# The attention output's product in three float32r passes in a fused AdaLN block

### What does this kernel compute?

```python
h = layernorm(x) * (1 + ca) + sa
q = elu(h @ Wq + bq) + 1            # 16 heads of 16
k = elu(h @ Wk + bk) + 1
v = h @ Wv + bv
kv = einsum('bhnd,bhne->bhde', k, v)
out = einsum('bhnd,bhde->bhne', q, kv)
out = out / (einsum('bhnd,bhd->bhn', q, k.sum(axis=2)) + 1e-6)
x = x + ga * (out @ Wo + bo)
h = layernorm(x) * (1 + cb) + sb
hidden = h @ W1 + b1
act = relu(hidden + phase * w_im * sin(theta + 0.1 * hidden) * 0.1)
x = x + gb * (act @ W2 + b2)
```

### What does the change do?

`qT` becomes two float32r tiles: ScalarE's copy out of PSUM writes `qT_hi`, and a new VectorE operation `qT_low` subtracts it from the PSUM bank to give `qT_lo`, twice per group. `mg` is likewise split by VectorE, once per batch, into `mg_hi` and `mg_lo`. The product calls `passes`. To make room, `nt` moves into the weights' staging tile and `kvx`, `ksr` and `mg` share one tile.

```diff
             def copy_qT(J, ch, banks=Q):
                 act.wait_ge(tr_q, 2 * J + ch + 1)
-                act.activation(qT[:, ch, :], banks[ch][:, :], ACT.Copy).then_inc(qT_s, 1)
+                act.activation(qT_hi[:, ch, :], banks[ch][:, :], ACT.Copy).then_inc(qT_hi_s, 1)
...
                 dve.tensor_tensor(mg[:, :].rearrange("p (h n) -> p h n", h=DC),
                                   KV[:, :].rearrange("p (h n) -> p h n", h=DC),
-                                  ga_b[:, :].unsqueeze(1).broadcast_to([P, DC, D]), ALU.mult).then_inc(mg_s, 1)
+                                  ga_b[:, :].unsqueeze(1).broadcast_to([P, DC, D]), ALU.mult).then_inc(mg_f, 1)
+                dve.wait_ge(mg_f, b + 1)
+                dve.tensor_copy(mg_hi[:, :], mg[:, :]).then_inc(mg_hi_s, 1)
+                dve.wait_ge(mg_hi_s, b + 1)
+                dve.tensor_tensor(mg_lo[:, :], mg[:, :], mg_hi[:, :].bitcast(F32), ALU.subtract).then_inc(mg_s, 1)
+
+            def qT_low(J, ch, banks=Q):
+
+                dve.wait_ge(qT_hi_s, 2 * J + ch + 1)
+                dve.tensor_tensor(qT_lo[:, ch, :], banks[ch][:, :], qT_hi[:, ch, :].bitcast(F32),
+                                  ALU.subtract).then_inc(qT_lo_s, 1)
...
                     if f == 0 and do_kv:
                         positive_part(H - 1, 3, b + LEAD - 1 if g == 0 else b + LEAD, 1 - g)
+                    if f == late and do_b:
+                        qT_low(J, 0)
+                        qT_low(J, 1)
                     if f == 2 + late and do_b:
                         add_x(J, 0, bj, gj)
...
-                    pe.wait_ge(qT_s, 2 * J + 2)
+                    pe.wait_ge(qT_lo_s, 2 * J + 2)
...
-                        last = pe.matmul(o[:, t * D:(t + 1) * D], qT[:, k, sl], mg[:, k * D:(k + 1) * D],
-                                         start=False, stop=t == 1 and k == DC - 1)
+                        last = passes(o[:, t * D:(t + 1) * D], (qT_hi[:, k, sl], qT_lo[:, k, sl]),
+                                      (mg_hi[:, k * D:(k + 1) * D], mg_lo[:, k * D:(k + 1) * D]),
+                                      False, t == 1 and k == DC - 1)
```

More of the change, by code:

```diff
@@ L107, in adaln_block @@
         kvm = sb("kvm", [P, DC, P])
-        kvx = sb("kvx", [P, DC, P])
-        ksr = sb("ksr", [P, DC, P])
+        kv_tmp = sb("kv_tmp", [P, 2, DC, P])
         kvT_ks = sb("kvT_ks", [P, 2 * D])
-        mg = sb("mg", [P, 2 * D])
+        mg_hi, mg_lo = sb("mg_hi", [P, 2 * D], F32R), sb("mg_lo", [P, 2 * D], F32R)
         qp = sb("qp", [P, TPG, D])
@@ L116, in adaln_block @@
         rno = sb("rno", [P, TPG * NH])
-        qT = sb("qT", [P, DC, N])
+        qT_hi, qT_lo = sb("qT_hi", [P, DC, N], F32R), sb("qT_lo", [P, DC, N], F32R)
         st_b = sb("st_b", [P, TPG, 6])
@@ L126, in adaln_block @@
         wk = sb("wk", [P, 4, N])
-        nt = sb("nt", [P, 2, N])
+        nt = stage[:, 0:2 * N].rearrange("p (a n) -> p a n", a=2)
         a_hi, a_lo = sb("a_hi", [P, 2, N], F32R), sb("a_lo", [P, 2, N], F32R)
@@ L152, in adaln_block @@
         g8, neg8, mag8, go8 = wk[0:BATCH, 0, :], wk[0:BATCH, 1, :], wk[0:BATCH, 2, :], wk[0:BATCH, 3, 0:2 * D]
-        qk8 = nt[0:BATCH, 0, :]
+        qk8 = er[0:BATCH, 0, :]
         b2f = qp[0:2, 0:2, :].rearrange("p t d -> p (t d)")
-        c8, th_rows = nt[0:BATCH, 1, 0:D], nt[0:4 * FC, 1, D:D + P]
+        c8, th_rows = er[0:BATCH, 1, 0:D], er[0:4 * FC, 1, D:D + P]
         b2h = qk_rows[:, 1, :]
+        kvx, ksr = kv_tmp[:, 0, :, :], kv_tmp[:, 1, :, :]
+        mg = kv_tmp[:, :, :, :].rearrange("p a h e -> p (a h e)")
         stage_qkv = stage[:, 0:DC * QKV].rearrange("p (k n) -> p k n", k=DC)
@@ L187, in adaln_block @@
             sem(n) for n in ("qk_mm", "v_mm", "relu_s", "qpos_s", "kpos_s", "exp_s", "q_s", "k_s", "v_s", "kv_mm"))
-        kv_rd, kv_ev, prep_tr, prep_cp, m_mm, mg_s = (
-            sem(n) for n in ("kv_rd", "kv_ev", "prep_tr", "prep_cp", "m_mm", "mg_s"))
+        kv_rd, kv_ev, prep_tr, prep_cp, m_mm, mg_f, mg_s = (
+            sem(n) for n in ("kv_rd", "kv_ev", "prep_tr", "prep_cp", "m_mm", "mg_f", "mg_s"))
         q_mul, n_sum, n_eps, n_rec, q_sc = (sem(n) for n in ("q_mul", "n_sum", "n_eps", "n_rec", "q_sc"))
-        tr_q, qT_s, o_mm, x1_s = (sem(n) for n in ("tr_q", "qT_s", "o_mm", "x1_s"))
+        tr_q, qT_hi_s, qT_lo_s, mg_hi_s, o_mm, x1_s = (
+            sem(n) for n in ("tr_q", "qT_hi_s", "qT_lo_s", "mg_hi_s", "o_mm", "x1_s"))
         curb_s, stat_b, aggr_b, ve_b_s, rs_b_s, xn_b_s = (
@@ L923, in _ @@
                 else:
+                    qT_low(0, 0, U)
+                    qT_low(0, 1, U)
                     add_x(0, 0, 0, 0, Y)
@@ L1241, in _ @@
                     m_products(0)
-            pe.wait_ge(qT_s, 2)
+            pe.wait_ge(qT_lo_s, 2)
             transpose_h(0, U)
```

### What did one profiled run look like?

How to read it: one execution, slowest core, us unless ns; L and a number is a source line. 1 busy time by engine, 2 the same in 40 slices (tenths; PEclk the granted TensorE clock), 3 DMA queues, 4 the chain that set the end, 5 groups by cost and what they waited for, 6 DMA issues and landing times. The chain is left out here.

```text
span 858.4 us, 13453 instructions
## 1 busy us (share of the span) xinstructions
PE 762.5 (89%) x4267; PEld 619.7 (72%) x4267; DVE 640.7 (75%) x1231; ACT 422.1 (49%) x682; POOL 557.5 (65%) x579
## 2 busy tenths in 40 slices
PE   6999698999798998989889997989989888888884
PEld 4767476877677876877768776877868777776764
DVE  4846775887969787697969788697868958676653
ACT  1434363656346464645536464454646553444442
POOL 2134365686667786576757776577856866778574
PEclk9989998999999998999999998999999999999999
DMA  4340000000200001000200002000000000000000
GB/s 174 120 150 13 0 1 1 13 26 1 81 7 32 1 15 64 12 25 0 80 0 12 25 0 80 12 25 0 31 0 12 24 1 32 2 24 7 25 26 24
DMA packets 9908, 25.26 MB, mean 29 GB/s; under 512 B 1026, under 2 KB 6222, under 8 KB 8852
## 3 DMA queue, kind: packets, MB, share of 16 engines
q1 hardware_dynamic: 9740, 24.81, 8.0%
q10 hardware_dynamic: 136, 0.05, 0.0%
HBM read 16.38 MB, written 8.48 MB: 29 GB/s over the span
## 5 line engine op out<-in xcount | busy, mean ns | idle before, releaser
L413 POOL TENSOR_TENSOR wk<-wk,nt 128x512 f32<-128x512 f32 x128 | 199.1, 1556 | 167.7 <-DVE nt L865 167.7
L559 ACT ACTIVATE wk<-wk 128x512 f32<-128x512 f32 x128 | 80.8, 631 | 161.7 <-POOL wk L413 161.6
L1025 PE MATMUL Y<-w_hi,a_hi 128*128 128x256 f32 x512 | 150.0, 293 | 6.7 <-DVE a_lo L877 6.7
L877 DVE SCALAR_TENSOR_TENSOR a_lo<-wk,a_hi 128x512 fp32r<-128x512 f32 x128 | 134.2, 1048 | 23.8 <-ACT a_hi L566 21.8
L871 DVE SCALAR_TENSOR_TENSOR wk<-wk,gcoef,U 128x512 f32<-128x512 f32 x128 | 94.2, 736 | 67.1 <-ACT wk L559 66.8
L1026 PE MATMUL Y<-w_lo,a_hi 128*128 128x256 f32 x512 | 143.1, 279 | 0.0
L1027 PE MATMUL Y<-w_hi,a_lo 128*128 128x256 f32 x512 | 142.8, 279 | 0.0
L1025 PE MATMUL U<-h_hi,w_hi 128*128 128x512 f32 x256 | 112.7, 440 | 12.2 <-DVE wk L871 10.1
L553 ACT ACTIVATE wk<-U,cur_f 128x512 f32<-128x512 f32 x128 | 86.9, 679 | 60.9 <-PE U L1027 60.9
L1025 PEld LDWEIGHTS Y<-w_hi,a_hi 128*128 128x128 f32 x512 | 96.9, 189 | 18.0 <-DVE a_lo L877 8.8
L865 DVE TENSOR_SCALAR nt<-wk 128x512 f32<-128x512 f32 x128 | 67.2, 525 | 51.7 <-ACT wk L553 51.6
(11 more groups left out here) (184 smaller groups left out, 1631.4 us busy)
## 6 DMA issues: line engine op xcount, KB each, us to landing
xr<-in_L_attn_x SPq DMA_DIRECT2D x8, 1024.0 KB, 5.2
out<-xr SPq DMA_DIRECT2D x16, 512.0 KB, 2.6
stage<-in_L_ffn_W SPq DMA_DIRECT2D x2, 1024.0 KB, 5.3
q_ring<-in_L_wmod SPq DMA_DIRECT2D x1, 1536.0 KB, 6.2
ga_b<-full_rows SPq DMA_DIRECT2D x8, 128.0 KB, 2.7
bv_b<-full_rows SPq DMA_DIRECT2D x8, 128.0 KB, 3.0
gb_b<-full_rows SPq DMA_DIRECT2D x8, 128.0 KB, 2.9
stage<-in_L_attn_Wq SPq DMA_DIRECT2D x1, 256.0 KB, 9.2
```

What stands on the lines that cost most here:

```text
L413: gp.tensor_tensor(wk[:, f % 4, :], wk[:, f % 4, :], nt[:, f % 2, :], ALU.subtract).then_inc(fr_s, 1)
L559: act.activation(wk[:, f % 4, :], wk[:, f % 4, :], ACT.Sin, scale=SIN_SCALE).then_inc(sn_s, 1)
L877: dve.scalar_tensor_tensor(out=a_lo[:, f % 2, :], in0=wk[:, f % 4, :], scalar=0.0, in1=a_hi[:, f % 2, :].bitcast(F32), op0=ALU.max, op1=AL ...
L1025: pe.matmul(out, a[0], b[0], start=first, stop=False)
```

### How long did it take before?

| | |
|---|---|
| median of three runs | 860.88 us |
| profiled execution, span | 858.4 us |
| mean granted TensorE clock | 0.964 |
| TensorE busy | 762.5 us (89%), 4267 matmuls |
| VectorE busy | 640.7 us (75%), 1231 instructions |
| GpSimd busy | 557.5 us (65%) |
| ScalarE busy | 422.1 us (49%) |
| the product with `mg` (L1117) | 256 instructions, 392 ns each, overlapping |
| longest of TensorE's waits | 26.3 us for `xn_b`, 13.4 us for `kvm`, 10.1 us for `add_sine` (L871) |

### What was expected?

The prediction took TensorE to set the pace where the change acts. 52 us of new stalls behind `add_sine` less 20.5 us saved on 32 product pairs gave net +31 us, so 890 us, range 868 to 906.

### Did it help?

The edit cost 7.3% of the run time.

The changed kernel takes 916.97 us (median of four runs, 913.02 to 919.06) against 859.27 us for the kernel before: a ratio of 1.0727 over the single runs, 95% interval 1.065 to 1.0804 (the quotient of the two medians, 1.067, lies inside it). The forecast was 890 us with a range to 906.

A forecast was written before the change was run, and what follows sets the result against it.

The forecast's parts named there:

- The stall: Chunk 0 of each window: TensorE idles for late `add_sine`, 2.6 us in eight windows, 4.4 in seven, 52 us in all.
- The first failed step: 32 product pairs with bias rows and next matmul: 2.49 us falls to 1.85, 0.64 less each, 20.5 us saved.
- The step behind it: Steady windows, at the attention output: TensorE sets the pace, busy some 40 to 44 of every 46 us.
- a term put at nothing: TensorE's granted clock after the new stalls: the prediction names no loss and gives no size.
- A term left out: Serial chain before the windows: the prediction names no added wait there and gives no size.
- The forecast of +31: Whole kernel: 52 us of new stalls against 20.5 us saved, net +31 us; slower by over 2% given 0.70.

### Why was the prediction wrong?

The main cause, stated outright: in chunk 0 of each window the new subtractions for q's low part stand in VectorE's in-order stream ahead of `add_sine`, which frees the bank for TensorE's next feed-forward product. VectorE therefore stops for q's transposes and their copies, and TensorE stops with it: its waits for `add_sine` rose from 10.1 to 62.0 us. With the subtractions moved behind `add_sine`, and all work the same, the kernel took 884.16 us instead of 916.97. With the plain float32 product put back and the subtractions left in their place it took 922.58 us, so the passes are not the cause.

- **The stall was forecast rightly in its mechanism; its total came out by some luck.** The prediction said that TensorE would idle some 2.6 us in eight windows and 4.4 us in seven, 52 us in all. The trace shows 2.23 us five times and 4.02 us six times, and 51.9 us more waiting for `add_sine`. By those two sizes the fifteen would have made 46 us; longer waits in the last windows, up to 5.87 us, made up the difference, and the prediction had not foreseen them. The Trainium skill, page "PSUM — Partial Sum Buffer", section "Engine vs sequencer instructions", says that VectorE's queue is strictly first in, first out; the trace agrees, with VectorE idle for 2.63 us while `add_sine` waits behind the subtraction. The work of the subtraction is the smaller part: cut to 8 of 512 columns, the kernel still took 912.68 us.
- **The first failed step: the saving, put at 20 us.** The prediction priced each pair of products at 0.64 us less, as if the bias rows in front would fall to 0.23 us. They still take 0.42 us, and the first pass behind them 0.22 instead of 0.115, so a pair saves 0.31 us: 32 x 0.31 = 10 us.
- **The step behind it: that TensorE sets the pace there.** The prediction read this from TensorE's 40 to 44 busy us of every 46. But TensorE stood 0.06 us behind `add_sine` of chunk 1 already, and at most 0.14 us in the eleven windows from the second to the twelfth. With the passes alone and no added VectorE work the kernel took 854.67 us against 860.99, ratio 0.995: of 10 us, some 4 arrive, and none of them in those eleven windows (539.95 us before, 540.37 with the passes). With VectorE's added work behind `add_sine` nothing arrives: 884.16 us with passes, 881.95 us with plain float32.
- **The largest miss, a term put at nothing: the clock.** The granted clock fell from 0.964 to 0.949 on average. Time lost at the lower level, estimated as span times what is missing from 1, is 858.4 x 0.036 = 30.9 us before and 917.2 x 0.051 = 46.8 us after, 15.9 us more. It comes behind the stalls: TensorE was empty for 2.30 us and then ran at a granted 0.50 (1.2 GHz) from 431.50 to 434.50, and in each of the eleven windows from the second to the twelfth such a stretch begins within 1.5 us of the end of the stall. The kernel before has one in every second window, behind waits of 1.63 and 2.16 us. With the subtractions moved behind `add_sine` the clock was 0.956 to 0.960. The Trainium skill, page "TensorE: Matmul & The Clock Gate", section "HAM oscillation — how this bites in real kernels", tells of the same pattern, waits between bursts that bring the clock down again; the trace agrees, with a stall at 427.90 and another that ends at 486.46, each followed by 0.50, though the first is shorter than the waits of that example.
- **A term left out: the start.** Before the windows begin the chain is serial, and the split of `mg` and the two subtractions lie on it: TensorE's wait for q rose from 1.6 to 3.7 us, the one for q's copy from 0.7 to 1.6. That is 3.0 us.

The sum by these sizes: 51.9 of waiting, 15.9 of clock, 3.0 at the start, less 10 for cheaper products, is 61 us; the spans differ by 58.8, and TensorE's waits for `a_lo`, which fell from 6.7 to 4.2 us, account for about the rest. The forecast of +31 missed 10 us of saving that was not there, 16 us of clock and 3 us at the start.

What the place of the subtractions does not explain is the rest: with them behind `add_sine` the kernel is still 25 us slower than before (884.16 against 858.69). The waits for `add_sine` are 32.5 us there, about half of them now at chunk 3 (1.11 us in the window that was read). So VectorE's 30 us of added work was not free at the second place either; with a plain product and only this work added the kernel took 881.95 us, 23 more than before. The traces of that kernel and of the one before, 22.0 us apart in span, divide this: 3.9 us ahead of the second window, 16.2 us in the eleven windows from there to the twelfth (556.14 us against 539.95), 2.0 us behind them. Of the 16.2 us, 9.8 are waits for `add_sine`, of which the kernel before had none there; the others were not parted by a run.

### What carries over to other kernels?

Before a cheaper operation is bought on the busiest engine, look at which wait ends last in the chunk where it stands: here TensorE was 89% busy and yet 0.06 us behind VectorE, so 10 us of cheaper matmuls gave about 4, and the work that feeds them cost 23. When an operation that waits for a late producer is put into an in-order stream, it must stand behind everything that others need soon; the same two instructions cost 33 us more a few places earlier, mostly through the wait and hardly through their own time. And price a new stall of TensorE with the clock that may follow it: here 52 us of stall came with an estimated 16 us more of lost clock.

### What did the runs show of the hardware?

- A stall of 2.3 us of TensorE (427.90 to 430.20), with 0.73 us of idle time shortly before it in an otherwise full stream, was followed by about 3 us at a granted 0.50. The forecast had none.
- Three float32r passes of 256 columns, 0.36 us from start to start (in the timeline after, nine of them lie between 491.68 and 492.75, 0.119 us each), replace a plain float32 product of 0.41 us (406.94 to 408.58 holds four). The gain of the products is small, 0.12 us of a pair (1.64 before, 491.23 to 492.75 after); the other 0.19 us is at the joint, where the first float32r matmul behind plain float32 took 0.42 us (408.58 to 409.00) and now takes 0.24.
- Bias rows on two partitions with 512 columns hold TensorE 0.42 us before the next matmul starts (490.81 to 491.23), whether plain float32 (0.43) or float32r follows.
